# Second edge stage: the vector output product with its weights held and 500 columns streamed, then transposed back

## The diff under test

The three matmuls per tile that made the vector part of the output (stationary: 125 columns of `mT_v`; moving: 32 columns of weights) are replaced by three per group: stationary the 32 columns of `w_out_v`, moving 500 columns of `mT_v`. Their result, in the bank of `ps_lin[0]`, has the channels on partitions; ScalarE copies it to `oT_v` (`copy_vec`), and four transposes (`turn_vec`) put it into `ps_out`. On TensorE `hidden` moves from ahead of `turn_h1` to behind `lin2`; on ScalarE `sigmoid` moves behind `copy_h1` and `copy_vec`. The two loads of a group count on one semaphore.

```diff
--- before.py
+++ after.py
@@ -1143,7 +1143,7 @@
         ps_mid_s, ps_mid_v = ps[0], ps[1:4]
         ps_esT, ps_hid, ps_hT_s, ps_hT_v = ps[0:4]
         ps_fc, ps_lin = ps[4:6], ps[6:8]
-        ps_out = ps[4:6]
+        ps_out, ps_oT = ps[4:6], ps[6]
         es = [sb(f"e1_es{b}", [P, TPG, 64]) for b in range(GB)]
         rows = [sb(f"e1_rows{b}", [NP, TPG, P], I32) for b in range(GB)]
         x1r = [sb(f"e1_x1r{b}", [P, TPG, X1W]) for b in range(GB)]
@@ -1173,22 +1173,22 @@
         same = [sb(f"e1_same{b}", [P, TPG, P]) for b in range(GB)]
         mT_s = sb("e1_mT_s", [96, TPG * P])
         mT_v = sb("e1_mT_v", [128, 3, TPG * P])
+        oT_v = sb("e1_oT_v", [VD, TPG * P])
         total = [sb(f"e1_total{b}", [P, TPG, AGW]) for b in range(GB)]
 
         starts = [sb(f"e1_starts{b}", [P, TPG], I32) for b in range(GB)]
         put = [sb(f"e1_put{b}", [P, TPG], I32) for b in range(GB)]
-        es_loaded = [sem(f"e1_es_loaded{b}") for b in range(GB)]
-        rows_loaded = [sem(f"e1_rows_loaded{b}") for b in range(GB)]
+        loaded = [sem(f"e1_loaded{b}") for b in range(GB)]
         gathered = [sem(f"e1_gathered{b}") for b in range(GB)]
         added = [sem(f"e1_added_{n}") for n in ("even", "odd")]
         (starts_copied, put_copied, stats_done, var_done, std_done, rstd_done, shift_done, h1_done, ea_done, same_made,
          es_turned, es_copied, h1_turned, h1_copied, hid_made, sig_done, silu_done, fc_made, fc_copied, lin_made,
-         lin_copied, mid_step, mid_done, sums_turned, sums_copied, out_made, total_copied) = (
+         lin_copied, mid_step, mid_done, sums_turned, sums_copied, out_made, total_copied, vec_made, vec_copied) = (
             sem("e1_" + n) for n in (
                 "starts_copied", "put_copied", "stats_done", "var_done", "std_done", "rstd_done", "shift_done",
                 "h1_done", "ea_done", "same_made", "es_turned", "es_copied", "h1_turned", "h1_copied", "hid_made",
                 "sig_done", "silu_done", "fc_made", "fc_copied", "lin_made", "lin_copied", "mid_step", "mid_done",
-                "sums_turned", "sums_copied", "out_made", "total_copied"))
+                "sums_turned", "sums_copied", "out_made", "total_copied", "vec_made", "vec_copied"))
         MID = 12
 
         with nc.Block() as block:
@@ -1201,9 +1201,9 @@
                         sp.wait_ge(es_turned, g - GB + 1)
                         sp.wait_ge(same_made, g - GB + 1)
                     sp.dma_start(es[b][:, :, :].rearrange("p t c -> p (t c)"),
-                                 es_v[:, bass.ds(g * (TPG * 64), TPG * 64)]).then_inc(es_loaded[b], 16)
+                                 es_v[:, bass.ds(g * (TPG * 64), TPG * 64)]).then_inc(loaded[b], 16)
                     sp.dma_start(rows[b][:, :, :].rearrange("p t q -> p (t q)"),
-                                 W["dst_rows"][bass.ds(g * (TPG * P), TPG * P)].partition_broadcast(NP)).then_inc(rows_loaded[b], 16)
+                                 W["dst_rows"][bass.ds(g * (TPG * P), TPG * P)].partition_broadcast(NP)).then_inc(loaded[b], 16)
 
                 in_turns(sp, NGR, GB, (load, 5, NGR))
 
@@ -1277,7 +1277,7 @@
 
                 def compare(turn, b):
                     g = GB * turn + b
-                    dve.wait_ge(rows_loaded[b], 16 * (turn + 1))
+                    dve.wait_ge(loaded[b], 32 * (turn + 1))
                     if reused(turn):
 
                         dve.wait_ge(sums_turned, g - GB + 1)
@@ -1400,6 +1400,12 @@
                         ins = nc.scalar.copy(mT_v[:, i, :], ps_mid_v[i][:, 0:TPG * P])
                     ins.then_inc(sums_copied, 1)
 
+                def copy_vec(turn, b):
+                    g = GB * turn + b
+                    act.wait_ge(vec_made, g + 1)
+                    act.wait_ge(out_made, g)
+                    nc.scalar.copy(oT_v[:, :], ps_oT[0:VD, 0:TPG * P]).then_inc(vec_copied, 1)
+
                 def copy_total(turn, b):
                     g = GB * turn + b
                     act.wait_ge(out_made, g + 1)
@@ -1412,8 +1418,8 @@
                                              ps_out[k][0:P, 0:2 * AGW].rearrange("p (t c) -> p t c", t=2))
                     ins.then_inc(total_copied, 1)
 
-                in_turns(act, NGR, GB, (copy_sums, -1, NGR), (copy_products, 1, NGR), (copy_es, 3, NGR), (sigmoid, 2, NGR), (copy_h1, 2, NGR),
-                         (copy_total, -1, NGR), (relu, 3, NGR), (root, 4, NGR))
+                in_turns(act, NGR, GB, (copy_sums, -1, NGR), (copy_products, 1, NGR), (copy_es, 3, NGR), (copy_h1, 2, NGR), (copy_vec, -1, NGR),
+                         (sigmoid, 2, NGR), (copy_total, -1, NGR), (relu, 3, NGR), (root, 4, NGR))
 
             @block.tensor
             def _(pe):
@@ -1421,7 +1427,7 @@
 
                 def turn_es(turn, b):
                     g = GB * turn + b
-                    pe.wait_ge(es_loaded[b], 16 * (turn + 1))
+                    pe.wait_ge(loaded[b], 32 * (turn + 1))
 
                     wait_for(pe, sums_copied, g - 3, NGR)
                     pe.wait_ge(es_copied, g)
@@ -1463,6 +1469,7 @@
                     ins.then_inc(fc_made, 1)
                     pe.wait_ge(h1_copied, g + 1)
                     pe.wait_ge(lin_copied, g)
+                    wait_for(pe, vec_copied, g - 2, NGR)
                     for j in range(TPG):
                         o, at = ps_lin[j // 2], j % 2 * D
                         nc.tensor.matmul(o[0:P, at:at + S0], hT_s[:, j * P:(j + 1) * P], T["w_in_s"][:, :],
@@ -1493,18 +1500,32 @@
                     g = GB * turn + b
                     pe.wait_ge(sums_copied, g + 1)
 
+                    wait_for(pe, lin_copied, g + 3, NGR)
+                    for i in range(3):
+                        ins = nc.tensor.matmul(ps_oT[32 * i:32 * i + 32, 0:TPG * P], T["w_out_v"][:, :], mT_v[:, i, :],
+                                               start=True, stop=True)
+                    ins.then_inc(vec_made, 1)
+
                     wait_for(pe, fc_copied, g + 3, NGR)
                     pe.wait_ge(total_copied, g)
                     for j in range(TPG):
                         o, at = ps_out[j // 2], j % 2 * AGW
                         nc.tensor.matmul(o[0:P, at:at + 96], mT_s[:, j * P:(j + 1) * P], T["w_out_s"][:, :],
                                          start=True, stop=True)
-                        for i in range(3):
-                            ins = nc.tensor.matmul(o[0:P, at + 96 + 32 * i:at + 128 + 32 * i],
-                                                   mT_v[:, i, j * P:(j + 1) * P], T["w_out_v"][:, :], start=True, stop=True)
+
+                def turn_vec(turn, b):
+
+                    g = GB * turn + b
+                    pe.wait_ge(vec_copied, g + 1)
+                    waits_alone(pe, T)
+                    for j in range(TPG):
+                        o, at = ps_out[j // 2], j % 2 * AGW
+                        ins = nc.tensor.transpose(o[0:P, at + 96:at + AGW], oT_v[:, j * P:(j + 1) * P],
+                                                  T["ident"][0:VD, 0:VD])
                     ins.then_inc(out_made, 1)
 
-                in_turns(pe, NGR, GB, (turn_sums, -1, NGR), (products, 1, NGR), (turn_es, 3, NGR), (hidden, 2, NGR), (turn_h1, 2, NGR), (lin2, -1, NGR))
+                in_turns(pe, NGR, GB, (turn_sums, -1, NGR), (products, 1, NGR), (turn_es, 3, NGR), (turn_h1, 2, NGR), (lin2, -1, NGR), (hidden, 2, NGR),
+                         (turn_vec, -1, NGR))
 
 
 def stage_nodes1(nc, T, W, sem, N, DR, out):
```

## The computation

```python
mid_s = jnp.concatenate([m_s1, m_s2], axis=-1)             # 96
mid_v = jnp.concatenate([m_v1, m_v2, m_v3], axis=1)        # 128 x 3
agg_s = jax.ops.segment_sum(mid_s, edge_dst, num_segments=n) * inv_nn
agg_v = jax.ops.segment_sum(mid_v, edge_dst, num_segments=n) * inv_nn
o_s = agg_s @ lin2_ws * a * _inv(S_MID)                    # 96 -> 96
o_v = jnp.einsum('nci,cd->ndi', agg_v, lin2_wv) * a[:, :, None] * _inv(V_MID)   # 128 -> 32, for each of 3
```

## The kernel as it stood

| what | before |
|---|---|
| time, median of 3 runs | 5684.57 us (5661.52 to 5699.55) |
| profiled execution: own time | 5674.74 us |
| profiled execution: span | 5672.9 us |
| mean granted TensorE clock of it | 0.891 |
| groups started from 4400 to 5000 us (L1220 x31) | 19.4 us each |
| busy from 4600 to 4650 us | PE 50.00, PEld 44.01, DVE 24.90, ACT 30.75, POOL 39.12 us |
| granted TensorE clock from 4600 to 4650 us | 0.72 |

### Profiler output for the unedited kernel

The page is one execution under the profiler, slowest core; times in us unless marked ns, Lnnn a source line. Parts: engine busy times, 40 slices in busy tenths (PEclk is TensorE's granted clock), DMA queues, the critical chain, the costliest instruction groups (busy, mean ns, idle before and its releaser), DMA issues. The chain is left out here.

```text
span 5672.9 us, 76940 instructions
## 1 busy us (share of the span) xinstructions
PE 5029.4 (89%) x23437; PEld 2408.0 (42%) x23437; DVE 3756.3 (66%) x5965; ACT 1506.7 (27%) x3116; POOL 3913.1 (69%) x2151
## 2 busy tenths in 40 slices
PE   4886888888899888888888888888869999997999
PEld 3663222222222222222222222222249898985666
DVE  4886777777777777777777777777734444444887
ACT  4552000000000000000000000000035665653776
POOL 1224777777777777777777777777647777774666
PEclk9787999999999999999999999999966777776999
DMA  6886666666666666666666666666523333335886
GB/s 192 290 292 200 163 157 157 161 161 155 163 156 160 157 160 159 159 160 157 160 160 161 161 161 161 161 160 159 135 44 58 59 57 59 57 47 164 308 308 232
DMA packets 619813, 897.73 MB, mean 158 GB/s; under 512 B 211206, under 2 KB 563057, under 8 KB 619726
## 3 DMA queue, kind: packets, MB, share of 16 engines
q1 hardware_dynamic: 395023, 809.89, 50.7%
q0 software_dynamic: 214400, 85.00, 10.5%
q10 hardware_dynamic: 10303, 1.77, 0.2%
HBM read 653.56 MB, written 241.31 MB: 158 GB/s over the span
## 5 line engine op out<-in xcount | busy, mean ns | idle before, releaser
L814 POOL TENSOR_TENSOR e_duoP<-e_x_v,e_a_v 128x1000 f32<-128x1000 f32 x400 | 1067.9, 2778 | 41.6 <-PE e_ps_u L1016 24.0
L806 POOL TENSOR_TENSOR e_duoP<-e_x_s,e_a_s 128x1000 f32<-128x1000 f32 x300 | 709.2, 2379 | 482.0 <-PE e_ps_u L1016 464.5
L1016 PE MATMUL e_ps_u<-e_duoD,t_w_pair 128*64 128x500 f32 x2800 | 791.5, 646 | 129.1 <-DVE e_duoD L874 129.1
L874 DVE TENSOR_TENSOR e_duoD<-e_x_s,e_a_s 128x1000 f32<-128x1000 f32 x500 | 734.1, 1512 | 173.9 <-PE e_ps_u L1016 167.0
L1016 PE MATMUL e_ps_u<-e_duoP,t_w_pair 128*64 128x500 f32 x2800 | 762.6, 637 | 10.8 <-POOL e_duoP L806 10.8
L907 DVE TENSOR_TENSOR e_prod<-e_ps_y,e_x_v 128x1500 f32<-128x1500 f32 x400 | 683.5, 1709 | 130.0 <-PE e_ps_r L1067 130.0
L829 POOL DMA_INDIRECT x<-e_total,e_put x200 | 516.3, 2582 | 272.7 <-issue 225.1
L907 DVE TENSOR_TENSOR e_prod<-e_ps_y,e_a_v 128x1500 f32<-128x1500 f32 x400 | 682.9, 1707 | 7.0 <-PE e_ps_y L1056 3.4
L1056 PE MATMUL e_ps_y<-e_sT,t_w_vec 64*128 64x500 f32 x1600 | 453.7, 644 | 226.6 <-DVE e_prod L907 226.6
L1067 PE MATMUL e_ps_r<-e_prod,t_sum_a 128*32 128x500 f32 x2400 | 407.1, 584 | 29.4 <-DVE e_prod L907 29.4
L1067 PE MATMUL e_ps_r<-e_prod,t_sum_x 128*32 128x500 f32 x2400 | 417.3, 597 | 0.0
(11 more groups left out here) (198 smaller groups left out, 8767.9 us busy)
## 6 DMA issues: line engine op xcount, KB each, us to landing
e_a_v<-a_v SPq DMA_DIRECT2D x600, 250.0 KB, 6.4
e_a_s<-a_s SPq DMA_DIRECT2D x400, 250.0 KB
e_x_v<-x_v SPq DMA_DIRECT2D x300, 250.0 KB, 5.0
e_x_s<-x_s SPq DMA_DIRECT2D x200, 250.0 KB
n_pre<-agg SPq DMA_DIRECT2D x49, 768.0 KB, 6.6
n_odd<-agg_odd SPq DMA_DIRECT2D x49, 768.0 KB, 7.6
agg<-e_zero SPq DMA_DIRECT2D x200, 187.5 KB, 6.5
agg_odd<-e_zero SPq DMA_DIRECT2D x200, 187.5 KB, 8.5
```

The costliest lines, as they stand in the source:

```text
L806: nc.gpsimd.tensor_tensor(out[:, :, :], bcast(x_s[:, k, :], 1, 2), a_s[:, 2 * m:2 * m + 2, :], ALU.mult).then_inc(made_p, 1)
L814: nc.gpsimd.tensor_tensor(out[:, :, :], bcast(x_v[:, i, k, :], 1, 2), a_v[:, i, 2 * m:2 * m + 2, :], ALU.mult).then_inc(made_p, 1)
L874: nc.vector.tensor_tensor(out[:, :, :], bcast(x_s[:, k, :], 1, 2), a_s[:, 2 * m:2 * m + 2, :], ALU.mult).then_inc(made_d, 1)
L1016: ins = nc.tensor.matmul(ps_u[half, 0:GE], T["w_pair"][:, first + n, :], x[:, n, :], start=(q == 0), stop=(q == len(BOTH) - 1))
```

## Timing with the edit

New time over old: 1.0117, so slower.

The changed kernel takes 5742.16 us (median of 4 runs, 5735.12 to 5754.87) against 5685.8 us (4 runs): ratio 1.0117, 95% interval 1.0087 to 1.0146 (the two medians alone give 1.0099, which lies in it). It is slower, where a small gain was forecast: 5670 us. The time lies just inside the upper end of the range, 5745 us. The profiled executions differ by the same amount: spans 5739.1 and 5672.9 us.

The account below looks back on a forecast made before the run. TensorE was taken to bound the second edge stage. 13.8 us of work, 5 us idle and some 0.4 us of signals made 19.2 us against 19.4 us; 50 groups save about 10 us: 5670 us, range 5615 to 5745 us.

Parts of the forecast that it names:

- two waits on TensorE: Second edge stage: `turn_vec` waits 2.3 us for four ScalarE copies; next `turn_sums` waits for table load, sigmoid, `silu`, 2.5 us.
- all idle time: Second edge stage, TensorE: the new waits, `lin_copied` included, leave some 5 us per group idle.
- The 0.7 us that it allowed for the copies of `products`: Second edge stage: 0.7 us for `lin_copied` ahead of the vector product, counted in the idle time per group.
- the streamed product: TensorE, second edge stage: six added instructions of 500 columns at 0.28 us, 1.7 us per group.
- the four transposes: TensorE, second edge stage: four added transposes, about 0.4 us per group.
- the saving by instructions: TensorE, second edge stage: 0.3 us saved per group at the upper clock level, 0.6 to 1 us at the lower.
- What pays for this is the clock: Second edge stage: a group's 14.2 us of work, now 13.8 us, runs mostly at the upper level, offsetting 5 us idle.
- the 14.2 us of the sum: Second edge stage, per group: 13.8 us of work plus some 0.4 us of signals, without the 5 us idle.
- The baseline: Second edge stage before the change: a group of four tiles takes 19.4 us.
- The strongest way to the other side: Second edge stage: clock stays near 0.8, group 21 us or more, kernel about 5770 us; slower by over 1%: chance 0.18.

## Looking back

### Why the prediction was wrong

The main cause, stated outright: the change puts `hidden` behind the output product on TensorE, and from `hidden` a chain of ScalarE and VectorE work (es copy, two h1 copies, vector copy, table load, sigmoid, `silu`) leads to the next `turn_sums`. That chain closes the group into a loop of 20.47 us in which TensorE is idle for 3.65 us, and the clock gave back only part of this. Undoing the place of `hidden` alone took the changed kernel from 5742.16 to 5637.35 us, from 1.2% above the kernel before to 0.6% below; putting the two moves alone into the kernel before made it 2.3% slower (5796.22 us). The new form of the product is itself a gain: with both moves undone the kernel takes 5619.33 us, 0.8% faster than before. The order cost more than the form gave.

The whole stage, 49 groups, in the kernel before and in the changed one. Each line has the window and its length, the busy time of PE, PEld, DVE, ACT and POOL, the granted clock, the DMA share and GB/s.

```profile
4192.54:5121.17 928.63, 925.25 (x4898) 824.81 (x4898) 420.05 (x1291) 551.64 (x1203) 697.74 (x465) 0.71 0.34 55
4193.42:5188.02 994.60, 807.65 (x4240) 631.44 (x4240) 421.01 (x1291) 573.15 (x1254) 721.41 (x465) 0.77 0.31 52
```

Per group TensorE's idle time rises from 0.07 to 3.82 us and its busy time falls from 18.88 to 16.48 us; the sum is 1.35 us more. Of the 2.40 us less of busy time some 0.8 us are the cheaper product (13.89 and 13.08 us for a group's work at granted clock 1.00, below); the other 1.6 us, as an estimate, are what the clock gave back.

Point by point:

- The prediction said that the new order makes two waits on TensorE, one ahead of `turn_vec` for four ScalarE copies and one ahead of `turn_sums` for table load, sigmoid and `silu`. Right: they are there, 2.22 and 1.43 us. It sized all idle time at 5 us; measured are 3.65 us (16.82 us busy in 20.47 us). The 0.7 us that it allowed for the copies of `products` (`lin_copied`) ahead of the vector product did not appear: TensorE has no other idle time in the group.
- It priced the streamed product at 1.7 us and the four transposes at 0.4 us, and so the saving by instructions at 0.3 us per group at the upper level. The product took 1.04 us at the upper level and 1.84 us at the lower, the transposes 0.65 and 1.12 us. The saving at the upper level is 0.8 us: a group's work of 13.89 us became 13.08 us, where it said 14.2 and 13.8 us.
- The step that failed: "What pays for this is the clock", a group's 13.8 us of work "should run mostly at that level". It did not. The granted clock of a whole group is 0.75, and the work takes 16.82 us, 3.7 us more than at the upper level. It misses the 14.2 us of the sum (13.8 us, and 0.4 us of signals, which no run shows apart) by 2.6 us per group; the smaller idle time gives 1.35 us back, and the group is 20.47 us instead of 19.2. That the miss is not larger is luck: the work had been priced 0.7 us too high. The first line is a group at the upper level in the changed kernel with `hidden` put back early. Then windows of the changed kernel: the whole group; from the h1 transposes into the streamed product; the stretch up to the end of `hidden`; the gap; `turn_vec` and half of `turn_sums`.

```profile
4472.38:4487.31 14.93, 13.08 (x90) 10.24 (x89) 6.82 (x18) 12.05 (x26) 12.22 (x8) 1.00 0.36 64
...
4598.33:4618.80 20.47, 16.82 (x89) 12.91 (x89) 8.78 (x28) 11.91 (x26) 15.97 (x11) 0.75 0.34 54
4603.60:4606.30 2.70, 2.70 (x13) 1.06 (x11) 1.04 (x4) 0.54 (x3) 2.40 (x2) 0.50 0.25 39
4606.70:4608.80 2.10, 2.08 (x13) 1.13 (x10) 0.00 (x0) 0.00 (x0) 1.80 (x2) 1.00 0.24 17
4608.80:4611.00 2.20, 0.00 (x0) 0.03 (x1) 0.00 (x0) 2.11 (x5) 1.90 (x2) 0.77 0.40 70
4611.00:4616.80 5.80, 4.37 (x19) 4.16 (x20) 0.68 (x2) 5.72 (x10) 3.77 (x5) 0.50 0.23 31
```

- The reasoning behind that step took the first edge stage, 88% busy at clock 0.9, as a sign that gaps keep the clock up. The kernel before could have warned: two groups in a row, the same 103 matmuls, both with TensorE busy throughout, one at 1.00 and one at 0.67. Windows before:

```profile
4589.10:4602.99 13.89, 13.89 (x103) 12.20 (x102) 7.26 (x20) 10.79 (x24) 12.06 (x7) 1.00 0.37 65
4602.99:4623.41 20.42, 20.42 (x103) 18.31 (x103) 9.37 (x31) 12.15 (x27) 15.58 (x12) 0.67 0.38 59
```

- The baseline was off too. The 19.4 us per group came from counting 31 starts in 600 us, which is exact to one start only: 32 groups from 4398.00 to 5005.60 us take 18.99 us each. From the first group to the last it is 18.95 us: mostly 20.4 us, and every fourth or fifth group 13.9 us, all at the upper level. 0.45 us over 50 groups is 22 us of the miss. After the change that short group is gone: of its 49 steps 44 take 20.3 to 20.6 us. The chain's waits lie in every group, so that even one at the upper level throughout would take about 17.5 us, as an estimate from the next point.
- Filling the 2.2 us gap ahead of `turn_vec` with two unused matmuls lifted the group's clock to 0.83 and left the time at 5728.17 us, ratio 1.0111 against 1.0117. So the clock's fall in that gap is real but is not what costs the time. Its fall in the rest of the loop is: three early groups of that kernel ran at granted clock 1.00 and took 17.5 to 17.7 us, some 3 us less than the later ones, although TensorE was idle no less in them. The loop is the chain (5.83 us from `hidden` to the next `turn_sums`, in an early and a later group of that kernel and in the changed one) and TensorE's other work, 11.65 us at the upper level and 14.64 us in the changed kernel.
- With the vector copy moved ahead of the es copy on ScalarE, which empties that gap, the wait moved ahead of `turn_sums` and grew to 3.74 us; the kernel took 5705.27 us. The loop through the sigmoid sets the time.
- The strongest way to the other side, that the clock stays near 0.8 and a group takes 21 us or more, was the right mechanism, with its 21 us and 5770 us somewhat too dark (20.30 us and 5742.16 us).
- The common semaphore of the two loads was not run alone, but the kernel with both moves undone has it and is faster than the one before. In the trace after, `turn_es` (L1436), which now waits for both loads, has no idle time ahead of it (0.0 us in 600).

In the row from 4603.60 us the h1 transposes run at granted clock 0.50 with TensorE busy throughout. The Trainium skill, "TensorE: Matmul & The Clock Gate", Part 4: PE-mode transpose, says that transposes don't count as TensorE activity in the way that other matmuls do. That they bring the level down is not shown here: no run took them away, the level was already lower when all but the first of them began, and in the short groups of the kernel before they ran at 1.00.

Left open: why the kernel before, the changed one and the one with the filled gap, with 0 to 3.65 us idle, settle on almost the same 20.4 to 20.5 us. The changed kernel does so by itself at two clocks: its early groups take this time with 4.5 us idle at 0.83, the later ones with 3.65 us idle at 0.75.

```profile
4252.44:4272.85 20.41, 15.90 (x89) 13.07 (x88) 8.64 (x27) 11.91 (x26) 14.18 (x11) 0.83 0.33 56
```

In two neighbouring groups of this length the level falls at about the same place, 5.6 us into both in the kernel before and 4.8 us into both in the changed one. That the clock's pattern and the group's length hold each other is argued, not shown. It is no rule for every order: with the vector copy first the groups go round through 18.4, 20.1, 20.3 and 19.7 us.

### What to carry to other kernels

When a part is moved back on a busy engine, follow everything that hangs on its result round the loop to that engine's next step, and add it up: here 1.15 us of `hidden` and 4.7 us behind it became part of every group. Split a change into its form and its order and time each; a good form (0.8% faster) was hidden by an order that cost 2.3%. Don't book idle time as paid back in full by the clock: here it gave back some 1.6 of 3.8 us. Take a stage's time per group from its first and last group, as a count of starts in a window can be one off, and look at the single groups, as a mean can hide a mix of two lengths.

### What the runs showed of the hardware

- Matmuls whose 32 columns of weights lie in different columns of the array overlap. In one group at granted clock 1.00 of the kernel with the filled gap, six instructions of 128x32 weights and 500 columns into three column positions took 1.04 us, 0.17 us each, and four of the same shape into one position 1.86 us, 0.46 us each: a gain of 2.7. The Trainium skill, "TensorE: Matmul & The Clock Gate", Part 3: Packing small matmuls, describes this and gives a measured gain of 2.38 for three column tiles; here it is a little more.

```profile
4311.89 1.04 PE L1508 MATMUL e_ps<-e_mT_v,t_w_out_v 128*32 128x500 f32 x6
...
4314.88 1.86 PE L1450 MATMUL e_ps<-t_w_pair,t_w_out_v 128*32 128x500 f32 x4
```

- The granted clock can fall to its lower level with TensorE busy the whole time: 13.89 and 20.42 us for the same 103 matmuls in neighbouring groups, a cost of 6.5 us, more than any wait of TensorE from 4500 to 4900 us in these runs (4.3 us the longest).
